# Routed experts of pairs 0 to 2 on tokens sorted by expert, in 128-row blocks behind the last pair's dense batches

## The chip, the cores and the metric

One Trainium2 chip, one NeuronCore of it. The time is device microseconds for one execution of the program on that core; the number compared is the median of several runs. The rows quoted below come from one profiled execution, whose own span is given beside the runs.

## The reference

A pre-norm decoder layer on 8 batches of 128 tokens with 256 channels, all in f32. Self attention has 16 heads and a causal window (64), cross attention 16 heads of 8 channels with a mask, and the feed-forward part is a mixture of eight routed experts, two per token, and one shared expert. Cut to what matters here:

```
x = x + attn(layernorm(x))
x = x + xattn(layernorm(x), ctx_2048, mask, mask)
xf = layernorm(x).reshape(1024, 256)
scores = sigmoid(xf @ gate_w.T)                       # 1024 x 8
sel = top_k(scores + expert_bias, 2).indices          # two experts of eight per token
for each token t, each e in sel[t]:
    r = xf[t] * scores[t, e]                          # scaled ahead of the expert
    routed[t] += (silu(r @ w1[e].T) * (r @ w3[e].T)) @ w2[e].T
shared = (silu(xf @ sw1.T) * (xf @ sw3.T)) @ sw2.T
out = x + routed + shared
```

A dense evaluation computes every expert for every token and weights it with a gate that is zero for six of eight; a sorted one gathers each expert's tokens first.

## The kernel before, in words

The kernel is one hand-written program for each engine: TensorE (PE), VectorE (DVE), ScalarE (ACT), GpSimd (POOL) and the DMA queue of SP. Each engine runs its instructions in the order of the text and they meet at semaphores; no scheduler moves anything, so a table in the text (JOBS, LAST_JOBS, FIRST_JOBS) sets the order.

The 8 batches go as four pairs of two (256 tokens). `body(i)` is one turn of a software pipeline over the pairs. First nine steps: self attention's exponentials of pair i+1, cross attention's maxima of pair i's first batch, projections of pair i+2. Then a loop over k in which TensorE works through the nine dense experts of pair i−1 (`ORDER`: the shared one first), mixed with small cross work; then the list `JOBS`, which holds the cross exponentials of the first batch and the rest of the maxima of the second; then `second_batch(i)`, cross attention's exponentials of the second batch beside self attention's maxima of pair i+2.

An expert step is `expert_up` (L958: four matmuls of 128x256, into two halves u1 and u3) and `expert_down` (L992: two matmuls, which accumulate over the experts). Between them DVE multiplies u with the gate (L1890, from g_bc, a broadcast copy of the gates that goes through device memory), ACT takes tanh (L1347), POOL multiplies (L1573) and DVE finishes h (L1899). In the rows an f32 matmul counts as two instructions and a transpose as one, so x8 of L958 is one `expert_up`.

Names for cross attention: L808 scores for the maxima, L1831 the DVE maximum (8 units a batch, 128x1024 each), L1737 to L1740 the maxima's split into parts, L817 their transposes, L851 the scores for the exponentials, L1311 the ACT exponential (8 units a batch), L873 the values, L738 and L763 self attention's output projection and the cross query. L721 and L728 turn attention outputs; routing, which ranks the eight experts of a token by comparison, is L1909 to L1922.

Pair 0 has no experts to mix in yet: there the jobs are `FIRST_JOBS`, maxima and exponentials interleaved unit by unit. The last pair's cross attention is mixed with pair 2's experts (`LAST_JOBS`), and its own two batches follow one at a time as dense turns (TURN0, TURN1; L958 with 128x128, L992), with the gates spread by transposes (L977, `gates_spread`). Each finished pair is added into xr and stored.

## Time and profile before

| | us |
|---|---|
| median of 3 runs | 389.93 |
| lowest, highest | 387.1, 390.07 |
| span of the profiled execution | 387.9 |
| PE busy in it | 317.4 (82%) |
| DVE, ACT, POOL busy | 239.2, 145.6, 102.4 |

The profiled execution is one run of the program with the hardware profiler on; its span runs from the first instruction to the last. It lies 2.0 below the median of the runs. A share of busy time is a mean over stages that are bound by different engines, so the stages are read one by one.

### The profile page before, as it was taken

Reading aid. Unit: us, or ns where it says so; the run is one execution under the profiler, and the core shown is the slowest. Engines: PE = TensorE matmul, PEld = TensorE weight load, DVE = VectorE, ACT = ScalarE, POOL = GpSimd, SP = SyncE. Lnnn points to the kernel's source line nnn. Section 1 sums busy time; section 2 is a strip of 40 time slices with the busy share of each in tenths; the row PEclk is TensorE's granted clock in tenths of the full one; section 3 lists DMA queues with packets and bytes.
Section 4 is the critical chain, followed back from the end, with each engine's and each line's share of the span. In section 5 each row is a group of like instructions: output and inputs, shape, how many; then the busy total and the mean of one; then the engine's idle time right before and its main releaser. Section 6 shows DMA issues by size and latency. Waiting matters only on the chain.

```text
span 387.9 us, 6638 instructions
## 1 busy us (share of the span) xinstructions
PE 317.4 (82%) x2516; PEld 203.9 (53%) x2535; DVE 239.2 (62%) x495; ACT 145.6 (38%) x234; POOL 102.4 (26%) x122
## 2 busy tenths in 40 slices
PE   2849787695669898999798799997874879979986
PEld 1746364452324465787333357873323647646875
DVE  6648446398756668678826657588366446542755
ACT  1122561343356434322485242224751223355221
POOL 5573423333120321463102102431010011200322
PEclk9995999999889999899999689999996869999999
DMA  7172814643665000745300003403000200000000
GB/s 230 30 184 61 205 43 85 185 166 85 181 160 167 3 2 17 212 114 140 93 4 3 2 2 113 135 15 96 4 0 2 98 13 3 3 29 3 0 15 14
DMA packets 30827, 28.27 MB, mean 73 GB/s; under 512 B 5932, under 2 KB 28172, under 8 KB 30668
## 3 DMA queue, kind: packets, MB, share of 16 engines
q1 hardware_dynamic: 28246, 26.83, 24.8%
q10 hardware_dynamic: 2550, 1.02, 1.1%
q8 instruction: 20, 0.33, 0.4%
q14 instruction: 11, 0.09, 0.1%
HBM read 13.63 MB, written 1.34 MB: 39 GB/s over the span
## 4 chain that ended last, share of the span: by engine, by line
PE 55%; DVE 13%; ACT 9%; SPq 8%; issue 7%; DMA 6%; POOL 2%; DVEq 0%; POOLq 0%
PE ps L958 16%; PE ps L992 7%; PE ps L873 5%; DVE max L1831 5%; ACT prob L1311 4%; PE ps L620 4%; PE ps L808 3%; PE ps L851 3%; SPq L463 3%; PE ps L664 2%; PE ps L705 2%; SPq L441 2%; PE ps L692 2%; PE ps L660 2%; PE ps L688 1%
## 5 line engine op out<-in xcount | busy, mean ns | idle before, releaser
L1831 DVE TENSOR_REDUCE max<-ps 128x4 f32<-128x1024 f32 x64 | 77.3, 1220 | 36.4 <-PE ps L808 36.3
L1311 ACT ACTIVATE prob<-ps 128x1024 f32<-128x1024 f32 x64 | 63.8, 1026 | 50.4 <-PE ps L851 50.2
L958 PE MATMUL ps<-xn1T,w_sb 128*128 128x256 f32 (+1 forms) x360 | 75.6, 357 | 4.7 <-DVE u L1890 2.5
L958 PEld LDWEIGHTS ps<-xn1T,w_sb 128*128 128x128 f32 x360 | 60.9, 200 | 14.7 <-DVE u L1890 3.3
L1573 POOL TENSOR_TENSOR u_times_u<-u 128x256 f32<-128x256 f32 (+1 forms) x45 | 29.4, 652 | 100.0 <-DVE u L1890 59.5
L992 PE MATMUL ps<-w_sb,hT 128*128 128x256 f32 x144 | 39.8, 395 | 4.3 <-DVE hT L1899 4.3
L873 PE MATMUL ps<-prob,v 128*32 128x256 f32 x512 | 38.8, 391 | 4.2 <-ACT prob L1311 4.0
L1769 DVE TENSOR_REDUCE max<-ps 128x4 f32<-128x512 f32 x32 | 21.5, 687 | 18.9 <-PE ps L664 18.9
L1347 ACT ACTIVATE tanh_u<-u 128x256 f32<-128x256 f32 (+1 forms) x45 | 16.6, 372 | 42.2 <-DVE u L1890 37.6
L1284 ACT ACTIVATE prob<-ps 128x512 f32<-128x512 f32 x32 | 19.0, 598 | 34.2 <-PE ps L692 34.2
L1890 DVE TENSOR_TENSOR u<-ps,g_bc 128x512 f32<-128x512 f32 (+1 forms) x40 | 23.2, 579 | 13.4 <-PE ps L958 8.5
L992 PEld LDWEIGHTS ps<-w_sb,hT 128*128 128x128 f32 x144 | 24.5, 190 | 12.3 <-DVE hT L1899 7.4
L1899 DVE SCALAR_TENSOR_TENSOR hT<-tanh_u,u_times_u 128x256 f32<-128x256 f32 (+1 forms) x45 | 21.6, 482 | 5.5 <-PE ps L992 2.3
L1559 POOL TENSOR_TENSOR v<-v2t,m_col 128x128 f32<-128x128 f32 x16 | 5.9, 401 | 63.7 <-PE ps L873 63.7
L1544 POOL TENSOR_TENSOR rstd<-var_eps,minus_half 128x2 f32<-128x2 f32 x13 | 9.1, 701 | 47.1 <-DVE var_eps L1703 47.1
L873 PEld LDWEIGHTS ps<-prob,v 128*32 128x32 f32 x512 | 11.3, 109 | 18.5 <-ACT prob L1311 8.6
L620 PE MATMUL ps<-xn1T,wqkv_sb 128*128 128x256 f32 x64 | 18.0, 437 | 0.7 <-ACT xn1T L1246 0.7
L808 PE MATMUL ps<-stack_0k,stack_0q 64*128 64x256 bf16 x128 | 13.4, 297 | 5.0 <-DVE max L1831 3.9
L664 PE MATMUL ps<-stack_k,stack_q 96*128 96x128 bf16 x96 | 11.3, 250 | 6.0 <-DMA stack_k<-parts 5.0
L1588 POOL TENSOR_TENSOR qk<-qk,parts 128x512 f32<-128x512 f32 x8 | 9.3, 1164 | 25.7 <-ACT parts L1324 20.9
L620 PEld LDWEIGHTS ps<-xn1T,wqkv_sb 128*128 128x128 f32 x64 | 13.7, 220 | 4.1 <-ACT xn1T L1246 1.1
L851 PE MATMUL ps<-stack_1q,stack_1k 64*128 64x256 bf16 x128 | 12.6, 275 | 3.9 <-ACT prob L1311 1.6
(142 smaller groups left out, 462.7 us busy)
## 6 DMA issues: line engine op xcount, KB each, us to landing
g_bc<-d_gates SPq DMA_DIRECT2D x12, 256.0 KB, 3.9
stack_q<-parts SPq DMA_DIRECT2D x18, 128.0 KB, 2.4
stack_1q<-parts SPq DMA_DIRECT2D x18, 128.0 KB, 2.5
stack_1k<-parts SPq DMA_DIRECT2D x18, 128.0 KB, 2.4
stack_k<-parts SPq DMA_DIRECT2D x15, 128.0 KB, 2.6
stack_0k<-parts SPq DMA_DIRECT2D x12, 128.0 KB, 3.1
stack_0q<-parts SPq DMA_DIRECT2D x12, 128.0 KB, 2.5
w_sb<-in_w SPq DMA_DIRECT2D x1, 1536.0 KB, 8.0
```

The source lines that it names most:

```text
L620: mm = pe.matmul(ps[:, (UP1, UP0)[n], D * t:D * (t + 1)], wqkv_sb[:, k, D * n + P * t:D * n + P * (t + 1)], xn1T[:, k, :], start=(k == 0), ...
L808: mm = pe.matmul(ps[:, PAIR_BANKS[pair] + half, D * t:D * (t + 1)], stack2[p][0][rows, u, a, P * t:P * (t + 1)], stack2[p][1][rows, u, a, ...
L851: mm = pe.matmul(ps[:, PAIR_BANKS[pair] + half, D * t:D * (t + 1)], stack2[p][1][rows, u, a, P * t:P * (t + 1)], stack2[p][0][rows, u, a, ...
L873: mm = pe.matmul(ps[32 * n:32 * n + 32, PV, D * (g // 2):D * (g // 2 + 1)], windows[:, first:first + 32], prob[:, h % 8, D * t:D * (t + 1) ...
L958: mm = pe.matmul(ps[:, banks_of(i, batches).up[n % 2], D * w + cols.start:D * w + cols.stop], w13_sb[:, e, k, w, :], xn3T[:, k, cols], sta ...
L992: mm = pe.matmul(ps[:, banks_of(i, batches).down, D * a:D * (a + 1)], hT[:, n % 2, P * a:P * (a + 1)], w2_sb[:, e, :], start=(n == 0 and a ...
L1311: act.activation(prob[:, 2 * (u % 4):2 * (u % 4) + 2, :], ps[:, bank:bank + 2, :], ACT.Exp).then_inc(exp2, 1)
L1573: nc.gpsimd.tensor_tensor(u_times_u3[:, n % 2, cols], u13[:, n % 2, 0, cols], u13[:, n % 2, 1, cols], ALU.mult).then_inc(wu_ready, 1)
L1769: v.tensor_reduce(max1[:, a, h0:h0 + 4], ps[:, self_bank(j, c), :].rearrange("p (g s) -> p g s", g=4), AX.X, ALU.max).then_inc(max1_done, 1)
L1831: v.tensor_reduce(max2[:, a].rearrange("p t (j u) -> p j t u", j=2)[:, :, :, u], ps[:, bank:bank + 2, :].rearrange("p j (t s) -> p j t s", ...
L1890: ins = v.tensor_tensor(u13[:, n % 2, :, cols], src, gate_row.broadcast_to([P, 2, cols.stop - cols.start]), ALU.mult)
L1899: v.scalar_tensor_tensor(hT[:, n % 2, cols], tanh_u[:, n % 2, cols], 1.0, u_times_u3[:, n % 2, cols], ALU.add, ALU.mult).then_inc(h_ready, 1)
```

## The change

Pairs 0 to 2 lose their 27 dense expert steps and the gate broadcast through device memory. What stands in their place:

- **Shared expert, per pair.** `shared_project` makes the shared expert's two halves and the eight gate logits in one pass (four matmuls, N = 264, tokens on the partitions), `shared_turn` transposes the hidden layer, `shared_project_down` finishes it, `shared_add` adds it to the residual.
- **Jobs.** All of pairs 0 to 2 now run the list FIRST_JOBS behind the nine steps; the last pair has a new LAST_JOBS of one entry per job.
- **Routing.** DVE's `prep_rank` and `prep_scale` rank the experts of a pair and write each token's row twice, scaled with the weight of its first and of its second expert. For pair 0 this stands in `second_batch(1)`, for pair 1 in `second_batch(2)`, for pair 2 in LAST_JOBS. There, `count_tokens` (PE) and `sort_tokens` (DVE, 17 short linked operations) give each of the 1536 rows its place in a buffer of 19 blocks of 128 rows, each block of one expert, and each block its weight offset.
- **Scatter.** ACT's queue fills the buffer d_sorted in device memory (three copies, 2432 rows of 1 KB, from x) behind `second_batch(0)`; POOL issues 12 indirect scatters of 128 rows each, once the index is ready.
- **Tail.** Behind TURN1's last matmul, PE loads 19 offsets into registers and runs `sorted_experts`: ten steps of two blocks, each four transposes, four up-matmuls at a register's column, two transposes and two down-matmuls. SP loads the rows in five chunks and stores the results in five; when all are stored, POOL issues 12 indirect gathers, DVE's `combine` adds them to xr, and three pairs are stored.

The diff, cut to its core:

```
-JOBS = (("exp", 0, 0), ("max", 4, 1), ("exp", 1, 2), ("max", 5, 0), ("exp", 2, 1), ("max", 6, 2), ("exp", 3, 0),
-        ("max", 7, 1), ("exp", 4, 1), ("exp", 5, 0), ("exp", 6, 1), ("exp", 7, 0))
...
-                if has_experts:
-                    expert_up(f, 0)
-                    experts_gates(f)
-                    expert_up(f, 1)
-                for k in range(E + 2):
-                    if has_experts and k + 2 <= E:
-                        expert_up(f, k + 2)
...
-                    if has_experts and k > 0:
-                        expert_down(f, k - 1)
...
+SORTED = PAIRS - 1
+TILES, RANKS = 2 * SORTED, 2
+GROUP = TILES * P * RANKS
+BLOCKS = (GROUP + E * (P - 1)) // P
+DUOS = (BLOCKS + 1) // 2
+CHUNK = 4
+SHARED = 2 * P * E
...
+LAST_JOBS = (("max", 0, 1, ("max", 8)), ("max", 1, 0, None), ("max", 2, 1, ("max", 9)), ("exp", 0, 0, ("max", 10)),
+             ("max", 3, 1, ("max", 11)), ("exp", 1, 0, ("exp", 1)), ("max", 4, 1, ("max", 12)), ("exp", 2, 2, None),
+             ("max", 5, 1, ("max", 13)), ("exp", 3, 0, ("exp", 2)), ("max", 6, 1, ("max", 14)),
+             ("exp", 4, 2, ("exp", 3)), ("max", 7, 1, ("max", 15)), ("exp", 5, 0, ("exp", 4)), ("turn", 1, 0, None),
+             ("exp", 6, 2, ("exp", 5)), ("exp", 7, 0, ("exp", 6)))
...
+            def sorted_load(c):
+                if c == 0:
+                    sp.wait_ge(scattered, 16 * RANKS * TILES)
+                last = min(CHUNK * (c + 1), BLOCKS)
+                sp.dma_start(token_rows[c // 2][:, CHUNK * (c % 2):CHUNK * (c % 2) + last - CHUNK * c],
+                             d_sorted[P * CHUNK * c:P * last].rearrange("(g p) d -> p g d", p=P)).then_inc(sorted_ld[c], 16)
+            def outputs_store(c):
+                last = min(CHUNK * (c + 1), BLOCKS)
+                sp.wait_ge(sp_out, (last + 1) // 2)
+                sp.dma_start(d_outputs[P * CHUNK * c:P * last].rearrange("(g p) d -> p g d", p=P),
+                             token_rows[c // 2][:, CHUNK * (c % 2):CHUNK * (c % 2) + last - CHUNK * c]
+                             ).then_inc(outputs_st, 16)
...
+            def shared_project(f):
+                pe.wait_ge(xT3_sb, f + 1)
+                if f == 0:
+                    pe.wait_ge(ld_experts, 16 * 4)
+                    pe.wait_ge(ld_gate, 16 * 3)
+                if f < SORTED - 1:
+                    pe.wait_ge(attn_ready, 2 * (f + 2) + 1)
+                for a in range(2):
+                    for k in range(KT):
+                        mm = pe.matmul(ps[:, shared_bank(f) + a, 0:2 * P + E], xn1T[:, k, P * a:P * (a + 1)],
+                                       w13_sb[:, k, SHARED:SHARED + 2 * P + E], start=(k == 0), stop=(k == KT - 1))
+                mm.then_inc(token_up, 1)
+            def shared_turn(f):
...
+            def count_tokens():
...
+                sel = sel_all[:].rearrange("p e m -> p (e m)")
+                for n in range(2):
+                    mm = pe.matmul(ps[:, SEL, P * n:P * n + E * TILES], order_sb[:, n, :], sel, start=True, stop=True)
+                mm.then_inc(counts, 1)
...
+            def sorted_turn(q):
+                for g in duo(q):
+                    pe.wait_ge(sorted_ld[g // CHUNK], 16)
+                wait(pe, sp_tokens, q)
+                for g in duo(q):
+                    for k in range(KT):
+                        mm = pe.transpose(ps[:, TURN_BANK, D * (g % 2) + P * k:D * (g % 2) + P * (k + 1)],
+                                          token_row(g)[:, P * k:P * (k + 1)], id_f[:])
+                mm.then_inc(sp_turned, 1)
+            def sorted_up(q, offsets):
+                pe.wait_ge(sp_tokens, q + 1)
+                wait(pe, token_h, SORTED + q - 1)
+                if q < 2:
+                    pe.wait_ge(u_ready, 2 * (E + 1))
+                for g in duo(q):
+                    for k in range(KT):
+                        mm = pe.matmul(ps[:, UP_BANKS[q % 2], D * (g % 2):D * (g % 2 + 1)],
+                                       sortedT[:, q % 2, D * (g % 2) + P * k:D * (g % 2) + P * (k + 1)],
+                                       w13_sb[:, k, bass.ds(offsets[g], 2 * P)], start=(k == 0), stop=(k == KT - 1),
+                                       skip_group_check=True)
+                mm.then_inc(token_up, 1)
...
+            def sorted_down(q, offsets):
+                pe.wait_ge(token_hT, SORTED + q + 1)
+                if q == 0:
+                    pe.wait_ge(spread_sb, 4)
+                wait(pe, sp_out, q)
+                for g in duo(q):
+                    mm = pe.matmul(ps[:, DOWN_BANK, D * (g % 2):D * (g % 2 + 1)], hT[:, q % 2, P * (g % 2):P * (g % 2 + 1)],
+                                   w2_sb[:, bass.ds(offsets[g], D)], start=True, stop=True)
+                mm.then_inc(token_down, 1)
+            def sorted_experts():
+                pe.wait_ge(offset_ready, 1)
+                _, offsets = nc.values_load_multi_w_load_instructions(
+                    offset[0:1, 0:BLOCKS], engines=[mybir.EngineType.PE], min_val=0, max_val=SHARED,
+                    skip_runtime_bounds_check_because="a count of at most eight experts, times the columns of one")
+                for n in range(DUOS + 2):
+                    if n < DUOS:
+                        sorted_turn(n)
+                    if n > 1:
+                        sorted_turn_hidden(n - 2)
+                    if 0 < n <= DUOS:
+                        sorted_up(n - 1, offsets)
+                    if n > 1:
+                        sorted_down(n - 2, offsets)
...
+                shared_project(f)
+                cross_turn_max(i, 0)
+                cross_project_keys(j)
+                cross_project_values(j)
+                self_by_depth(j, 1)
+                shared_turn(f)
+                shared_project_down(f)
+                jobs(i)
+                second_batch(i, True, has_next)
...
+            prep_turn(SORTED - 1)
+            shared_project(SORTED - 1)
...
+                if (kind, u) == ("max", 2):
+                    shared_turn(SORTED - 1)
+                if (kind, u) == ("exp", 1):
+                    shared_project_down(SORTED - 1)
+                    count_tokens()
...
+            sorted_experts()
...
+            tokens = x.rearrange("b s d -> (b s) d")
+            for first in range(0, BLOCKS * P, B * P):
+                n = min(B * P, BLOCKS * P - first)
+                act.dma_start(d_sorted[first:first + n], tokens[0:n]).then_inc(sorted_fill, 16)
...
+            pool.wait_ge(index_ready, 1)
+            pool.wait_ge(sorted_fill, 16 * ((BLOCKS * P + B * P - 1) // (B * P)))
+            for f in range(SORTED):
+                pool.wait_ge(scaled_ready, f + 1)
+                for n in range(4):
+                    scatter(f, n)
+            inverse_deviation(2, TURN0)
...
+            pool.wait_ge(outputs_st, 16 * len(sorted_ld))
+            for f in range(SORTED):
+                for n in range(4):
+                    gather(f, n)
...
+            def prep_rank(f):
+                dve.wait_ge(ez_ready, f + 1)
+                if f == 0:
+                    dve.wait_ge(ld_gate, 16 * 3)
+                own = rank_all[:, 2 * f:2 * f + 2]
+                rank_links(own, BOTH)
+                v.tensor_scalar(sel_all[:, :, 2 * f:2 * f + 2].rearrange("p e m -> p m e"), own, float(RANKS), None, ALU.is_lt
+                                ).then_inc(sel_ready, 1)
+                for r in range(RANKS):
+                    ins = v.scalar_tensor_tensor(top[:, r, 2 * f:2 * f + 2], own, float(r), score[:], ALU.is_equal, ALU.mult)
+                steps.link(ins)
+                steps.link(v.tensor_reduce(weight[:], top[:, :, 2 * f:2 * f + 2], AX.X, ALU.add))
+            def prep_scale(f):
+                if f == 0:
+                    dve.wait_ge(parts1_ready, PAIRS - 1)
+                elif f == SORTED - 1:
+                    dve.wait_ge(stack1_ld, N_STACK1 * PAIRS)
+                for r in range(RANKS):
+                    for a in range(2):
+                        ins = v.tensor_scalar(scaled[f][:, 2 * r + a], xn3[:, a, :], weight[:, r, a:a + 1], None, ALU.mult)
...
+            def sort_tokens():
...
+                dve.wait_ge(counts, 1)
+                steps.link(v.tensor_tensor_scan(upto, seg, tally, 0.0, ALU.mult, ALU.add))
+                steps.link(v.tensor_scalar(room[:], upto[:, TILES - 1::TILES], float(P - 1), None, ALU.add))
...
+                v.tensor_copy(index[:], chosen).then_inc(index_ready, 1)
+                steps.link(v.tensor_tensor(past, ends[0:1, :].rearrange("p (o e) -> p o e", o=1).broadcast_to([1, BLOCKS, E]),
+                                          starts.rearrange("p (b o) -> p b o", o=1).broadcast_to([1, BLOCKS, E]), ALU.is_le))
+                steps.link(v.tensor_reduce(owner, past, AX.X, ALU.add))
+                v.tensor_scalar(offset[:], owner, float(2 * P), None, ALU.mult).then_inc(offset_ready, 1)
...
+            def combine(f):
+                dve.wait_ge(gathered[f], 64)
+                for n in range(4):
+                    part = xr[:, f, n % 2, :]
+                    ins = v.tensor_tensor(part, part, back_row(4 * f + n), ALU.add)
+                    if n == 1:
+                        steps.link(ins)
+                ins.then_inc(x3_ready, 1)
...
+                        if i > 0 and c == 1:
+                            prep_rank(i - 1)
+                            prep_scale(i - 1)
...
+            def jobs(i):
+                for kind, u, pair, free in FIRST_JOBS:
+                    if kind == "max":
+                        cross_max(i, 1, u, pair)
+                        if i > 0 and u == 1:
+                            shared_add(i - 1)
...
+                    if u == 0:
+                        prep_rank(SORTED - 1)
+                    if u == 1:
+                        shared_hidden(SORTED - 1)
+                        prep_scale(SORTED - 1)
+                    if u == 2:
+                        shared_add(SORTED - 1)
+                        sort_tokens()
...
+            for n in range(DUOS + 1):
+                if n < DUOS:
+                    sorted_tokens(n)
+                if n > 0:
+                    sorted_hidden(n - 1)
+            for f in range(SORTED):
+                combine(f)
```

What that does to the order of instructions is shown at three places. The first is TensorE's row at pair 1 just behind the nine steps. Before (w_sb holds the experts' weights, xn1T the transposed tokens, id_f an identity):

```order
L721 MATMUL ps<-id_f,o 128x128 x4
L958 MATMUL ps<-xn1T,w_sb 128x256 x4
L965 MATMUL ps<-id_f,gates 8x128 x2
L958 MATMUL ps<-xn1T,w_sb 128x256 x8
L817 MATMUL ps<-id_b,mparts 128x128 x2
L747 MATMUL ps<-ctx_sb,wx_sb 128x256 x2
L755 MATMUL ps<-wx_sb,ctx_sb 128x128 x4
L728 MATMUL ps<-id_f,o1n 128x128 x2
L958 MATMUL ps<-xn1T,w_sb 128x256 x4
L992 MATMUL ps<-w_sb,hT 128x256 x2
L958 MATMUL ps<-xn1T,w_sb 128x256 x4
```

and now (stack_1k and stack_1q are the cross keys and queries, L856 the scores for the maxima, L887 those for the exponentials, L963 the shared expert with the gate columns):

```order
L770 MATMUL ps<-id_f,o 128x128 x4
L963 MATMUL ps<-w_sb,xn1T 128x264 x4
L865 MATMUL ps<-id_b,mparts 128x128 x2
L797 MATMUL ps<-ctx_sb,wx_sb 128x256 x2
L805 MATMUL ps<-wx_sb,ctx_sb 128x128 x4
L777 MATMUL ps<-id_f,o1n 128x128 x2
L970 MATMUL ps<-id_f,u_times_u 128x128 x2
L976 MATMUL ps<-w_sb,hT 128x256 x2
L856 MATMUL ps<-stack_1k,stack_1q 128x256 x12
L887 MATMUL ps<-stack_1q,stack_1k 128x256 x4
L856 MATMUL ps<-stack_1k,stack_1q 128x256 x4
L788 MATMUL ps<-wout_sb,attnT 128x256 x4
```

The expert steps between the cross work are gone, one wide pass and four small matmuls stand in their place, and the maxima's scores that were spread over the later expert steps follow at once.

The second place is TensorE's end. Before, the program ended behind the last `expert_down` of TURN1:

```order
L992 MATMUL ps<-w_sb,hT 128x256
L958 MATMUL ps<-xn1T,w_sb 128x128 x4
L992 MATMUL ps<-w_sb,hT 128x256
L958 MATMUL ps<-xn1T,w_sb 128x128 x4
L992 MATMUL ps<-w_sb,hT 128x256 x4
L171 UNCONDITIONAL_BRANCH
```

Now ten steps follow, of which one is shown (the first line turns two blocks' rows, L1016 turns the hidden layer of the step before the last; each ISA or REGISTER_ALU line works out an address from a register):

```order
L996 MATMUL ps<-id_f,stack_0q 128x128 x4
L1016 MATMUL ps<-id_f,u_times_u 128x128 x2
L1007 ISA
L1007 MATMUL ps<-w_sb,qk 128x256
L1007 ISA
L1007 MATMUL ps<-w_sb,qk 128x256
L1007 ISA
L1007 MATMUL ps<-w_sb,qk 128x256
L1007 ISA
L1007 MATMUL ps<-w_sb,qk 128x256
L1026 REGISTER_ALU
L1026 MATMUL ps<-w_sb,hT 128x256
```

All of it is added behind the last dense matmul. The third place is POOL's end. Before (L1573 multiplies hidden layers, L1544 takes an inverse deviation):

```order
L1559 TENSOR_TENSOR v<-v2t,m_col 128x16x8 x4
L1544 TENSOR_TENSOR rstd<-var_eps,minus_half 128x2
L1573 TENSOR_TENSOR u_times_u<-u 128x256 x9
L1544 TENSOR_TENSOR rstd<-var_eps,minus_half 128x2
L1573 TENSOR_TENSOR u_times_u<-u 128x128 x4
L1544 TENSOR_TENSOR rstd<-var_eps,minus_half 128x2
L1573 TENSOR_TENSOR u_times_u<-u 128x128 x14
```

and now (L1682 and L1651 are those two; qk, swapped and parts are the buffers that hold the scaled rows of pairs 0, 1 and 2, stack_q and stack_k those that take the gathered ones):

```order
L1651 TENSOR_TENSOR rstd<-var_eps,minus_half 128x2
L1687 DMA d_sorted<-qk,index 2432x256 x4
L1687 DMA d_sorted<-swapped,index 2432x256 x4
L1687 DMA d_sorted<-parts,index 2432x256 x4
L1651 TENSOR_TENSOR rstd<-var_eps,minus_half 128x2
L1682 TENSOR_TENSOR u_times_u<-u 128x128 x4
L1651 TENSOR_TENSOR rstd<-var_eps,minus_half 128x2
L1682 TENSOR_TENSOR u_times_u<-u 128x128 x14
L1693 DMA stack_q<-d_outputs,index 128x256 x8
L1693 DMA stack_k<-d_outputs,index 128x256 x4
```

The 12 scatters stand ahead of the inverse deviation of the last pair's first batch, and the 12 gathers behind everything.

## Rows read from the trace of the kernel before

**Rows 1.** The page's first part: busy us, share of the span, instructions.
```profile
PE 317.4 (82%) x2516; PEld 203.9 (53%) x2535; DVE 239.2 (62%) x495; ACT 145.6 (38%) x234; POOL 102.4 (26%) x122
```
**Rows 2.** Windows: PE, PEld, DVE, ACT, POOL busy (x count); clock, DMA share, GB/s.
```profile
94.00:117.60 23.60, 15.86 (x144) 7.25 (x142) 14.59 (x28) 10.78 (x14) 5.85 (x5) 0.86 0.55 146
153.20:187.30 34.10, 32.94 (x154) 25.71 (x154) 26.15 (x50) 8.02 (x17) 16.50 (x16) 0.95 0.57 152
187.30:198.70 11.40, 8.79 (x115) 2.96 (x114) 6.16 (x9) 8.06 (x9) 0.00 (x0) 1.00 0.12 37
231.90:276.40 44.50, 40.07 (x268) 27.52 (x268) 29.73 (x59) 14.95 (x25) 12.29 (x14) 1.00 0.27 79
300.00:355.00 55.00, 48.69 (x357) 30.73 (x354) 26.09 (x58) 21.10 (x31) 7.46 (x10) 0.90 0.08 26
```
**Rows 3.** The chain that ended last: start us, us, what; one expert step.
```profile
172.04 0.86 PE ps L992 x4
172.91 1.73 PE ps L958 x8
```
**Rows 4.** Timeline, PE, pairs 0 and 1: start us, us, [idle before <-releaser].
```profile
97.72 2.80 PE L738 MATMUL ps<-wout_sb,attnT 128*128 128x256 f32 x8
113.17 0.29 PE L817 MATMUL ps<-id_b,mparts 128*128 128x128 bf16 x2 [1.42 <-DVE mparts L1740]
117.69 0.39 PE L851 MATMUL ps<-stack_0q,stack_0k 64*128 64x256 bf16 x4 [0.29 <-DMA stack_0q<-mT]
151.53 0.60 PE L721 MATMUL ps<-id_f,o 128*128 128x128 f32 x4
160.94 0.28 PE L817 MATMUL ps<-id_b,mparts 128*128 128x128 bf16 x2
163.14 1.99 PE L958 MATMUL ps<-xn1T,w_sb 128*128 128x256 f32 x8
167.56 1.89 PE L738 MATMUL ps<-wout_sb,attnT 128*128 128x256 f32 x8
```
**Rows 5.** Timeline, DVE, pair 0's jobs.
```profile
94.59 4.62 DVE L1831 TENSOR_REDUCE max<-ps 128x4 f32<-128x1024 f32 x4 [0.86 <-PE ps L808]
100.55 0.69 DVE L1792 TENSOR_TENSOR xr<-ps,x_in 128x512 f32<-128x512 f32 x1 [1.35 <-PE ps L738]
105.72 1.23 DVE L1831 TENSOR_REDUCE max<-ps 128x4 f32<-128x1024 f32 x1 [0.49 <-PE ps L808]
```
**Rows 6.** Timeline, DVE, first and last of the eight linked operations of a pair's routing.
```profile
299.85 0.17 DVE L1909 TENSOR_SCALAR den<-ez 128x16 f32<-128x16 f32 x1 [2.02 <-ACT ez L1339]
...
301.74 0.29 DVE L1922 TENSOR_REDUCE rank<-above 128x16 f32<-128x128 f32 x1
```
**Rows 7.** Timeline, PE and SP, the last pair's dense turns and the last store.
```profile
354.99 1.04 PE L977 MATMUL ps<-id_f,gates 128*128 128x128 f32 x8
384.14 1.13 PE L992 MATMUL ps<-w_sb,hT 128*128 128x256 f32 x4 [0.33 <-DVE hT L1899]
385.76 0.33 SPq L479 DMA_DIRECT2D out<-xr  x1
```
**Rows 8.** Groups by line and form: xcount | busy us, mean ns | idle before, releaser.
```profile
L1863 DVE TENSOR_TENSOR xr<-xr,ps 128x256 f32<-128x256 f32 x8 | 3.3, 418 | 6.5 <-PE ps L902 6.5
L1584 POOL TENSOR_TENSOR parts<-qk,parts 128x1024 bf16<-128x1024 f32 x3 | 6.4, 2128 | 5.1 <-ACT parts L1271 3.2 <-DVE mparts L1740 1.9
L1544 POOL TENSOR_TENSOR rstd<-var_eps,minus_half 128x2 f32<-128x2 f32 x13 | 9.1, 701 | 47.1 <-DVE var_eps L1703 47.1
L1311 ACT ACTIVATE prob<-ps 128x1024 f32<-128x1024 f32 x64 | 63.8, 1026 | 50.4 <-PE ps L851 50.2
```
**Rows 9.** DMA issues: xcount, KB each, median us from issue to landing.
```profile
stack_q<-parts SPq DMA_DIRECT2D x18, 128.0 KB, 2.4
...
w_sb<-in_w SPq DMA_DIRECT2D x1, 1536.0 KB, 8.0
```
**Rows 10.** Timeline, ACT's queue issuing a DMA; PE waiting behind ACT's copy.
```profile
1.22 0.48 ACTq L1417 DMA_DIRECT2D sin_sb<-in_sin  x1
...
131.34 0.63 PE L602 MATMUL ps<-id_f,xn 128*128 128x128 f32 x4 [0.49 <-ACT o L1316]
```

1061 lines of the change are left out of this document (512 added, 549 removed).

## The prediction

> **What bounds the kernel now.** I read the busy shares first. TensorE works 82% of the span and the next engine, DVE, 62% [rows 1], so TensorE's own work is the first thing to count. Then the windows, since the share is a mean: in pair 1's expert stretch TensorE is busy 32.94 of 34.10 us, in the stretch behind it only 8.79 of 11.40, in pair 0's jobs, which have no experts mixed in, 15.86 of 23.60 [rows 2]. This is what the reader is to see: the expert steps are the filler that keeps TensorE busy while cross attention waits for DVE and ACT. Without them the same cross work leaves TensorE a third idle. Last the chain of waits: in the expert stretches it runs over TensorE alone, 0.86 and 1.73 in turn [rows 3], so an expert step costs 2.59 there and DVE, POOL and ACT are hidden.
>
> **What is removed.** 27 steps x 2.59 = 70 us of TensorE. The shared expert comes back per pair as a pass of 264 columns (1.73 x 264/256 = 1.8), two transposes (half of the 0.60 that four take [rows 4], 0.3) and two down-matmuls (0.86): 2.9, three times 8.8. So TensorE loses 61 us ahead of the tail. How much of that leaves the span is decided stage by stage.
>
> **Pair 1.** Before, from the end of its last turn in the nine steps (151.53 + 0.60 = 152.1 [rows 4]) to the second batch at 198.7 [rows 2]: 46.6. After, the same stretch is two parts. First the shared pass 1.8, maxima's transposes with keys and values (160.94 to 163.14, 2.2 [rows 4]), shared turn and down 1.2, and about 0.8 of waits for the hidden layer: 6.0. Then the jobs in pair 0's order. Their length I take from pair 0 itself: from the first maximum on DVE at 94.59 [rows 5] to the transposes of the parts at 113.17 is 18.6, and from there to the first score of the second batch, which waits for a DMA, at 117.69, another 4.5 [rows 4]. That list now also holds `shared_add` on DVE (0.69, like the other 128x512 addition from PSUM [rows 5]), and self attention's projection at full clock takes 1.89 in place of 2.80 [rows 4]: 18.6 + 4.5 + 0.7 − 0.9 = 22.9. Bounds: 18.5, if the DMA's 4.5 finds cover, and 25, if the list starts with DVE late. So 6.0 + 22.9 = 28.9, a gain of 17.7. Against it stands the new routing on DVE in the middle of `second_batch(1)`: eight linked operations (299.85 to 302.03, 2.2 [rows 6]), some 0.8 for weights, four scalings of 128x256 (0.42 each by the nearest such row [rows 8], 1.7): 4.7 of DVE. Self attention's maxima stand behind it on DVE, and TensorE waits for their banks; it is two banks ahead, which covers two maxima's time, 2.5. I take 2.0 lost, bounds 0 and 4.7. Net gain 15.7.
>
> **Pair 2.** 231.9 to 276.4 is 44.5 now [rows 2]; after 28.9, a gain of 15.6. Its `second_batch` has no next pair to cover the routing of pair 1, so I take 2.9 of 4.7 lost: 12.7.
>
> **Last pair.** Routing of pair 2 starts at 299.85 [rows 6]; now the logits come out of the wide pass (1.8 in place of small matmuls of about 0.6), so 301.1. From there DVE is the chain: eight maxima at 1.23 (9.8), routing and weights 3.0, two operations for the shared hidden layer 1.1, scalings 1.7, one addition 0.7, 17 sort links at 0.2 (0.17 for a small one [rows 6]) 3.4, parts 0.9: 20.6. Between maxima DVE waits 0.49 for TensorE [rows 5], seven times 3.4. That gives 325.1. Then 4.5 as at pair 0 to the first score of the second batch, eight exponentials at 1.03 [rows 8] with 1.6 of lead and values: 339.4; score, logits and routing 3.3: 342.7. The gates' spread (L977) stands at 354.99 now [rows 7]: a gain of 12.3.
>
> **The fill.** Three DMA issues on ACT's queue at 0.48 each stand ahead of the copy for which TensorE waits at 131.34 already [rows 10], so none of 1.4 is hidden: 1.5 lost, bounds 0 and 3 (the copies move 2.5 MB, and the stack loads of pair 1 share the DMA engines with them, of which 0.57 are busy [rows 2]).
>
> Dense end: 384.14 + 1.13 = 385.3 now [rows 7], minus 15.7, 12.7 and 12.3, plus 1.5: **346.1**. With all bounds the gain of 39.2 lies between 31 and 48.
>
> **The tail, which nothing covers.**
> - Register loads. No row shows one. Below 0 is excluded, since they are new instructions on the engine that leads; bounds 0 (TensorE's sequencer runs ahead under the last matmuls) and 19 x 0.19 = 3.6 (19 single steps of the smallest kind of operation shown, 0.17 [rows 6]). I take 2.0.
> - The sorted pass. One step: four transposes 0.60, four up 1.73, two transposes 0.30, two down 0.86 = 3.5. Of twelve turns of the loop eight are full, 28; the first two fill (0.6, a copy, then 2.3: 3.6), the last two drain (2.0, then the whole chain tanh, products, transposes, copy, down, eviction: 3.6): 37.2, with some waits of 0.33 like those of the dense turns [rows 7] **38**. Bounds 36 and 46 (0.8 more per step, if the chain over ACT and DVE doesn't fit between).
> - Eviction and store of the last chunk: 0.6 + 2.4 for a DMA of that size [rows 9] = 3.0.
> - The 12 gathers, each 128 rows, on POOL. No row shows an indirect DMA. The nearest ones: a DMA's issue costs its queue 0.48 [rows 10], POOL's smallest operation 0.70, its largest 2.13 [rows 8]. I take an operation plus an issue, 1.2, since the index is short: 12 x 1.2 + 2.4 landing = **16.8**; bounds 8.0 (the transfer alone, as one load of 1536 KB [rows 9]) and 12 x 2.13 + 2.4 = 28.
> - `combine` of the last pair: four additions at 0.42 [rows 8] 1.7; the store 0.33 and its landing, to the span's end, 2.5 [rows 7].
>
> 346.1 + 2 + 38 + 3.0 + 16.8 + 1.7 + 2.5 = 410.1. The profiled execution's own span was 387.9, 2.1 behind the issue of the last store [rows 7], and the median of the runs lies 2.0 above that span, so **412.1**.
>
> The Trainium skill's page "Runtime: NRT & Kernel Launch", section "Instruction fetch mechanics", puts a register load at about 200 ns per register. By it the loads would be 19 x 0.2 = 3.8, an estimate, and the sum 413.9; no run here shows one so far.
>
> The scatter I cost at nothing: the index is there after three maxima with the routing, the shared expert's operations and the sort (301.1 + 13.6 + 1.5 of waits = 316), 12 x 1.2 = 14.4 on POOL end at 330.5, and the inverse deviation of the last pair's first batch, which is queued behind them, is wanted some 6 us into the second batch's exponentials, at 336. Cover ends at 1.67 each; at 2.13 it costs 5.5.
>
> **Rivals.**
> 1. *Cheap gathers.* POOL only hands over, and the DMA engines' time counts: 12 x 128 KB = 1536 KB, which one load moved in 8.0 [rows 9], in place of 16.8: 412.1 − 8.8 = **403**. For it: a DMA of 128 KB needs only 2.4. Against: a gather has an address for each row, and POOL's smallest operation is already 0.70. The skill's page "DMA: Bandwidth & Descriptors", section "Anatomy of one DMA — SWDGE (gpsimd) path", speaks for this case: it calls descriptor generation small and puts most of a fixed 2 us into the write's receipt.
> 2. *Dear indirect DMAs.* 2.13 each: gathers +11.2, scatters +5.5: **429**. For it: POOL's 128x1024 operation takes that, and a gather has as many rows as that has partitions.
> 3. *The other side: TensorE's share holds.* If the stages without experts kept TensorE at 82%, as the mean has it, the dense end would be (317.4 − 61)/0.82 = 313, and with the tail's 64 and the 2.0 the time **379**. It decides from a dense end of 324 on (388 minus 64), a gain of 61 in place of 39; with the last pair's 12 that asks each job list to run in 12 in place of 22.9. Against it: its eight maxima alone are 9.8 on DVE and its eight exponentials 8.2 on ACT, and pair 0 ran the list with TensorE at 67% [rows 2].
> 4. *A pass bound by its hand-overs*, 46 in place of 38: 420, inside my own range.
>
> **How the numbers follow.** A measurement of this kernel can hardly tell 1%, 3.9 us, from no change. The forecast, 403 to 424 by the terms' bounds mixed, has 0.62; cheap gathers 0.14; dear ones 0.14; the other side 0.06; the rest, 0.04, is cheap gathers with short job lists (403 − 9 = 394). From 396 to 430 no more than 2 in 10 is left out. Faster by over 1% is the other side and a little: 0.07. Within 1%: 0.05. Slower: 0.88.
>
> **What would show it.** In the changed profile: the last dense matmul near 346 (right if 337 to 354), TensorE at two thirds in the job lists of pairs 1 and 2, with DVE's maxima as what it waits for; second batches a few us longer with TensorE waiting for DVE's routing; the pass near 3.6 a step; POOL issuing 12 gathers over 14 us while every other engine is idle. I am wrong if the dense end comes before 324, if gathers take under 0.5 each, or if the pass runs into the dense turns.

## The result, and the profile after

The changed kernel takes 417.16 us (median; 416.55 to 418.44) where the one before took 389.61 beside it: a ratio of 1.0714, 95% interval 1.0666 to 1.0761, 27.5 us slower. Forecast were 412 and a range of 396 to 430. Its profiled execution has a span of 414.7, and the median of the runs lies 2.5 above it. From here on, medians, ranges and ratios leave out the three runs (one each of three kernels) that were over 1.5% slower than the fastest run of their kernel.

The busy shares of the page, to be read beside [rows 1]:

```profile
PE 299.5 (72%) x2396; PEld 179.4 (43%) x2396; DVE 238.3 (57%) x524; ACT 149.0 (36%) x240; POOL 105.5 (25%) x120
```

TensorE lost only 18 us of work and 10 points of its share; no other engine gained much. Windows of the changed kernel: the jobs of pairs 1 and 2, the last pair's first part, the sorted pass, and what follows it (columns as in [rows 2]):

```profile
163.60:187.00 23.40, 16.44 (x145) 6.82 (x144) 13.93 (x23) 10.27 (x13) 7.24 (x6) 0.78 0.51 138
224.40:247.40 23.00, 15.26 (x143) 6.67 (x142) 13.93 (x23) 9.94 (x12) 4.72 (x5) 0.85 0.30 79
250.00:300.00 50.00, 29.57 (x226) 13.09 (x222) 33.80 (x84) 13.83 (x18) 7.34 (x11) 0.66 0.03 12
351.30:390.60 39.30, 35.55 (x171) 28.29 (x171) 14.62 (x30) 12.63 (x30) 0.00 (x0) 0.96 0.17 58
390.60:414.70 24.10, 0.00 (x0) 0.00 (x0) 4.56 (x12) 0.37 (x1) 11.71 (x12) 0.58 0.37 114
```

The first two lines are the job lists: TensorE is busy 70% and 66%, close to pair 0's 67% [rows 2], and they last 23.4 and 23.0 where 22.9 was forecast. The last line is the price: 24 us in which TensorE does nothing and POOL works half the time. Where each stage begins is read from single rows of TensorE's timeline. Before (start, duration; the first scores of the second batches of pairs 1 and 2, the turn of pair 2's tokens, and the first dense up of the last pair):

```profile
198.74 0.39 PE L851 MATMUL ps<-stack_1q,stack_1k 64*128 64x256 bf16 x4
...
276.45 0.39 PE L851 MATMUL ps<-stack_0q,stack_0k 64*128 64x256 bf16 x4
...
295.96 1.08 PE L921 MATMUL ps<-id_f,xn 128*128 128x128 f32 x4 [3.60 <-DVE xn L1706]
...
353.99 1.16 PE L958 MATMUL ps<-xn1T,w_sb 128*128 128x128 f32 x8
```

After, the same places, with the last turn ahead of each pair's stretch (L770, which was L721), the last dense matmul, and then the pass:

```profile
155.05 0.66 PE L770 MATMUL ps<-id_f,o 128*128 128x128 f32 x4
...
186.99 0.39 PE L887 MATMUL ps<-stack_1q,stack_1k 64*128 64x256 bf16 x4
...
217.94 0.66 PE L770 MATMUL ps<-id_f,o 128*128 128x128 f32 x4
...
247.42 0.39 PE L887 MATMUL ps<-stack_0q,stack_0k 64*128 64x256 bf16 x4
...
272.47 1.09 PE L949 MATMUL ps<-id_f,xn 128*128 128x128 f32 x4 [3.14 <-DVE xn L1819]
...
317.64 1.16 PE L1081 MATMUL ps<-xn1T,w_sb 128*128 128x128 f32 x8 [0.27 <-ACT ez L1461]
...
348.87 1.13 PE L1107 MATMUL ps<-w_sb,hT 128*128 128x256 f32 x4 [0.33 <-DVE hT L1997]
351.29 0.63 PE L996 MATMUL ps<-id_f,stack_0q 128*128 128x128 f32 x4 [1.29 <-issue]
...
353.26 3.52 PE L1007 MATMUL ps<-w_sb,qk 128*128 x8
...
361.06 0.60 PE L996 MATMUL ps<-id_f,stack_0q 128*128 128x128 f32 x4
...
364.63 0.60 PE L996 MATMUL ps<-id_f,stack_0k 128*128 128x128 f32 x4
...
389.89 0.67 PE L1026 MATMUL ps<-w_sb,hT 128*128 x2 [0.46 <-ACT hT L1444]
```

From such starts (the turn of pair 2 stood at 231.23 before, the end of the second batch of pair 1 at 211.09 before and 200.85 after):

| stage | before | after | change | forecast |
|---|---|---|---|---|
| up to pair 1's last turn | 151.5 | 155.1 | +3.5 | +1.5 |
| pair 1 to its second batch | 47.2 | 31.9 | −15.3 | −17.7 |
| its second batch | 12.4 | 13.9 | +1.5 | +2.0 |
| nine steps of pair 2 | 20.1 | 17.1 | −3.0 | 0 |
| pair 2 to its second batch | 45.2 | 29.5 | −15.7 | −15.6 |
| from there to the turn of its tokens | 19.5 | 25.1 | +5.5 | +2.9 |
| last pair to its first dense up | 58.0 | 45.2 | −12.9 | −12.3 |
| dense turns to their end | 31.3 | 32.4 | +1.1 | 0 |
| **dense end** | 385.3 | 350.0 | **−35.3** | −39.2 |
| behind it | 2.6 | 64.7 | **+62.1** | +61.4 |

The 64.7 are 1.3 to the first transposes (2.0 forecast), 39.3 for the pass (38), 3.1 to the first gather (3.0), 16.9 for the gathers (16.8), 4.1 for additions and store (4.2). The gathers on POOL, and DVE's last additions:

```profile
393.68 1.06 POOL L1693 DMA_INDIRECT stack_q<-d_outputs,index  x1 [45.02 <-DMA d_outputs<-o]
395.05 0.96 POOL L1693 DMA_INDIRECT stack_q<-d_outputs,index  x1 [0.30 <-issue]
...
407.80 0.95 POOL L1693 DMA_INDIRECT stack_k<-d_outputs,index  x1 [0.30 <-issue]
```
```profile
410.58 1.56 DVE L2109 TENSOR_TENSOR xr<-xr,stack_k 128x256 f32<-128x256 f32 x4 [3.57 <-DMA stack_k<-d_outputs,index]
```

Most gathers occupy POOL for 0.95 and the next one begins 0.30 later, which is 1.25 apiece; a few take up to 1.09, and the twelve together 15.1. From the start of the last to the addition that waited for it are 2.78.

### The profile page after: what moved, and what is told of

It is laid out like the page before. It is cut to its first block, busy times and chain, and to the rows that moved or that the text cites. A ratio compares the mean times of both kernels' runs of the same rounds, so it can differ in the third digit from the quotient of the medians.

```text
span 414.7 us, 6416 instructions
## 1 busy us (share of the span) xinstructions
PE 299.5 (72%) x2396; PEld 179.4 (43%) x2396; DVE 238.3 (57%) x524; ACT 149.0 (36%) x240; POOL 105.5 (25%) x120
## 4 chain that ended last, share of the span: by engine, by line
PE 41%; DVE 23%; issue 17%; ACT 6%; POOL 5%; DMA 5%; SPq 2%; ACTq 0%; POOLq 0%; DVEq 0%
DVE max L1934 9%; PE ps L909 6%; PE ps L856 4%; PE ps L1081 4%; PE ps L669 3%; PE ps L887 3%; ACT prob L1390 2%; PE ps L709 2%; PE ps L737 2%; PE ps L754 2%; POOL stack_q L1693 2%; PE ps L680 2%; PE ps L713 1%; PE ps L813 1%; PE ps L1107 1%
## 5 line engine op out<-in xcount | busy, mean ns | idle before, releaser
L909 PE MATMUL ps<-prob,v 128*32 128x256 f32 x512 | 45.5, 442 | 5.2 <-ACT prob L1390 5.0
L856 PE MATMUL ps<-stack_1k,stack_1q 64*128 64x256 bf16 x128 | 14.2, 311 | 16.7 <-DVE max L1934 14.7
L1651 POOL TENSOR_TENSOR rstd<-var_eps,minus_half 128x2 f32<-128x2 f32 x13 | 9.2, 704 | 47.0 <-DVE var_eps L1816 47.0
L1007 PE MATMUL ps<-w_sb,qk 128*128 x76 | 19.9, 407 | 0.0
L1693 POOL DMA_INDIRECT stack_q<-d_outputs,index x8 | 7.8, 972 | 47.2 <-DMA d_outputs<-o 45.0
L1081 PE MATMUL ps<-xn1T,w_sb 128*128 128x128 f32 x144 | 18.8, 278 | 1.0 <-DVE u L1986 0.5
L856 PE MATMUL ps<-stack_0k,stack_0q 64*128 64x256 bf16 x128 | 13.8, 307 | 7.8 <-DVE max L1934 7.6
L1081 PEld LDWEIGHTS ps<-xn1T,w_sb 128*128 128x128 f32 x144 | 17.6, 192 | 2.2 <-DVE u L1986 0.9
L709 PE MATMUL ps<-keep_sb,id_b 128*128 128x512 bf16 x32 | 14.2, 442 | 6.0 <-DMA stack_k<-parts 4.2
L1666 POOL TENSOR_TENSOR v<-v2t,m_col 128x128 f32<-128x128 f32 x16 | 5.9, 396 | 47.2 <-PE ps L909 47.2
L737 PE MATMUL ps<-keep_sb,id_b 128*128 128x512 bf16 x32 | 12.8, 399 | 5.9 <-DMA stack_q<-mT 3.1
L2101 DVE SCALAR_TENSOR_TENSOR u_times_u<-tanh_u,ps 128x256 f32<-128x256 f32 (+1 forms) x10 | 4.1, 408 | 21.3 <-ACT tanh_u L1434 21.3
L856 PEld LDWEIGHTS ps<-stack_1k,stack_1q 64*128 64x128 bf16 x128 | 4.0, 98 | 27.7 <-DVE max L1934 21.3
L1007 PEld LDWEIGHTS ps<-w_sb,qk 128*128 128x128 f32 x76 | 14.5, 201 | 1.9
L754 PE MATMUL ps<-prob,v 128*32 128x128 f32 x256 | 14.1, 293 | 1.0 <-ACT prob L1363 0.6
```

The costliest lines, as they stand in the source:

```text
L709: pe.matmul(bank, id_b[:], keep_sb[:, 0].rearrange("p g s -> p (g s)"), start=True, stop=False, skip_group_check=True)
L737: pe.matmul(bank, id_b[:], keep_sb[:, 1].rearrange("p g s -> p (g s)"), start=True, stop=False, skip_group_check=True)
L754: mm = pe.matmul(ps[32 * n:32 * n + 32, DOWN, P * g:P * (g + 1)], v1[:, j % 2, a, 4 * g + n, :], prob1[:, c % 2, P * n:P * (n + 1)], start ...
L856: mm = pe.matmul(ps[:, PAIR_BANKS[pair] + half, D * t:D * (t + 1)], stack2[p][0][rows, u, a, P * t:P * (t + 1)], stack2[p][1][rows, u, a, ...
L909: mm = pe.matmul(ps[32 * n:32 * n + 32, PV, D * (g // 2):D * (g // 2 + 1)], windows[:, first:first + 32], prob[:, h % 8, D * t:D * (t + 1) ...
L1007: mm = pe.matmul(ps[:, UP_BANKS[q % 2], D * (g % 2):D * (g % 2 + 1)], sortedT[:, q % 2, D * (g % 2) + P * k:D * (g % 2) + P * (k + 1)], w1 ...
```

## The experiments

**The tail left out.** Edit, in all engines: the pass, its loads and stores, the gathers and the additions.

```
-            sorted_experts()
...
-                if n < DUOS:
-                    sorted_tokens(n)
...
-                    gather(f, n)
```

> The sorted pass, its loads and stores, the gathers and the combining additions are left out, so the routed experts of pairs 0 to 2 are missing from the output; routing, sort, fill and scatters stay. Theory (the stages ahead of the tail gained what the trace of the change shows, and the tail is added to them with nothing in common): the dense end stays at 350 in the trace and one store of 2.6 follows, span 352.6, time about 355, that is 62 below the changed kernel and 34 below the one before. Rival (part of the dense stages' time hangs on the tail, for instance on transfers or buffers it prepares): the dense end comes more than 3 us before 350.

Measured: 354.45 (352.71 to 356.04), ratio to the kernel before 0.9087, interval 0.9047 to 0.9128. That is 62.7 below the changed kernel, and the table has 62.1 for what was added behind the dense end. So the tail is an addend, as the theory has it, and by the times nothing ahead of it hangs on it; the stages themselves are not read from this run.

**The gathers left out.**

```
-            pool.wait_ge(outputs_st, 16 * len(sorted_ld))
-            for f in range(SORTED):
-                for n in range(4):
-                    gather(f, n)
```

> The 12 gathers and the combining additions are left out (the routed experts of pairs 0 to 2 are missing from the output); the pass and the stores of its results stay, and the pairs are stored behind them. Theory (POOL's issue of 12 indirect DMAs is the chain, 1.25 each, 15.1, plus 2.8 of landing and 0.8 of additions): 417.2 - 18 = about 399. Rival (POOL only hands over, the transfers' time counts, which the stores behind them would then show in their place): above 405.

Measured: 402.53 (402.12 to 403.46), 14.6 below the changed kernel, between the two numbers. The rows of that kernel settle it: its last pass matmul and the stores of the pairs.

```profile
392.75 0.67 PE L1027 MATMUL ps<-w_sb,hT 128*128 x2 [0.46 <-ACT hT L1445]
```
```profile
396.28 1.44 SPq L532 DMA_DIRECT2D out<-xr  x3
```

From the end of the pass (393.4) to the span's end at 400.4 are 7.0, where the changed kernel has 24.1: 17.1 less, close to the theory's 18. That the time fell by less is the dense end, which stood 2.9 later in that execution, ahead of anything the edit touches.

**Constant columns.**

```
-                _, offsets = nc.values_load_multi_w_load_instructions(
-                    offset[0:1, 0:BLOCKS], engines=[mybir.EngineType.PE], min_val=0, max_val=SHARED,
...
+                offsets = [2 * P * (E * g // BLOCKS) for g in range(BLOCKS)]
```

> The 19 offsets are constants in place of registers (each block then uses an expert by its number, not the one of its tokens). Theory (the loads cost the 1.29 us of issue ahead of the first transposes, and addresses from registers nothing): -1.3, about 416. Rival by the 200 ns per register that the notes state: -3.8, about 413.4. Second rival (the address work between the matmuls slows each step): the step falls below 3.5 from 3.57 and the time by 2 or more.

Measured: 416.04 (412.14 to 417.28), 1.1 less, as the theory has it; but the runs spread over 5, so that the times alone exclude neither rival, and the rows have to decide. In the trace the first transposes follow the last dense matmul at once:

```profile
350.72 1.13 PE L1105 MATMUL ps<-w_sb,hT 128*128 128x256 f32 x4 [0.34 <-DVE hT L1995]
351.68 0.60 PE L996 MATMUL ps<-id_f,stack_0q 128*128 128x128 f32 x4
...
353.62 1.89 PE L1007 MATMUL ps<-w_sb,qk 128*128 128x256 f32 x8
...
388.32 0.70 PE L1026 MATMUL ps<-w_sb,hT 128*128 128x256 f32 x2 [0.38 <-ACT hT L1442]
```

The 1.29 of issue are gone, and the pass takes 37.3 in place of 39.3. Of these 2.0 the full steps account for little (3.55 from one step's transposes to the next one's, 359.77 to 363.32, in place of 3.57). 1.6 is in the first up-matmuls, 1.89 here and 3.52 in the changed kernel. That is the granted clock, not the address: with the register loads in place, the kernel with the later fill (below) ran the same matmuls in 1.89. Of the six kernels whose loads stand behind the dense turns, the other five took 3.13 to 3.58 for them. So the loads hold TensorE up for 1.3, and the pause mostly costs the clock behind it, another 1.2 to 1.7. These 1.3 are the idle time that is seen; how much of the loads ran under the last dense matmuls, no row shows.

**The fill on SP's queue.**

```
-                act.dma_start(d_sorted[first:first + n], tokens[0:n]).then_inc(sorted_fill, 16)
...
+                        sp.dma_start(d_sorted[first:first + n], tokens[0:n]).then_inc(sorted_fill, 16)
                     self_max(s)
```

> The three copies that fill the buffer are issued by SP's queue in its idle time behind the second pair's loads, in place of ACT's queue. Theory (TensorE waited for ACT's issues, 2.2 us): -2.0 to -2.5, about 415. Rival (ACT's copy wasn't what ended last, or the copies' transfers collide with the loads there as they did before): no change, 417.

Measured: 415.04 (414.58 to 419.77), 2.1 less, which is the theory's number but not clear of the spread of the runs; the rows show the cause. In the changed kernel ACT's queue issued from 131.13 for 2.16 and TensorE waited 2.49 for ACT's copy; with the fill moved it waits 0.48, as before [rows 10]. The projection behind it (wqkv_sb) ran mostly at half clock after that wait, 3.41, and takes 1.99 with the fill moved, as before. Of the two fences the first is the changed kernel.

```profile
134.12 0.63 PE L651 MATMUL ps<-id_f,xn 128*128 128x128 f32 x4 [2.49 <-ACT o L1395]
...
135.42 3.41 PE L680 MATMUL ps<-wqkv_sb,xn1T 128*128 128x256 f32 x8
```
```profile
133.08 0.63 PE L655 MATMUL ps<-id_f,xn 128*128 128x128 f32 x4 [0.48 <-ACT o L1399]
...
134.38 1.99 PE L684 MATMUL ps<-wqkv_sb,xn1T 128*128 128x256 f32 x8 [0.24 <-ACT xn1T L1329]
```

So the fill cost 2.0 of waiting and 1.4 of clock, 3.4 in these rows.

**Routing ahead of the second batch.**

```
                 cross_max_parts(i, 1)
+                if i > 0:
+                    prep_rank(i - 1)
+                    prep_scale(i - 1)
```

> The ranking and scaling on DVE of pairs 0 and 1 moves from the middle of the second batch to the end of the jobs ahead of it, where DVE has 5.6 and 6.7 idle. Theory (the 3.9 us of DVE held back the maxima and through their banks TensorE): -1.4 for pair 1 and -2.3 for pair 2, about 413.5. Rival (the second batch of pair 2 is bound by the DMA of the last pair's queries and by its exponentials): -1 or less, 416 or more.

Measured: 412.41 (410.76 to 412.76), 4.75 less. First score of each second batch, its end in pair 1 and the turn of tokens in pair 2:

```profile
185.93 0.39 PE L887 MATMUL ps<-stack_1q,stack_1k 64*128 64x256 bf16 x4
...
198.28 0.28 PE L722 MATMUL ps<-id_b,mparts 128*128 128x128 bf16 x2
...
246.02 0.39 PE L887 MATMUL ps<-stack_0q,stack_0k 64*128 64x256 bf16 x4
...
268.65 1.09 PE L949 MATMUL ps<-id_f,xn 128*128 128x128 f32 x4 [3.60 <-DVE xn L1819]
```

The second batch of pair 1 takes 12.4 in place of 13.9, as long as before the change, and the stretch of pair 2 22.6 in place of 25.1. These are the theory's 1.4 and 2.3. The 4.75 are more than their sum of 3.7; the profiled spans differ by 3.8. In that trace 1.2 is gained ahead of the edit and 1.2 lost in pair 2's nine steps, where more matmuls ran at half clock, so nothing beyond the 3.7 is shown to come from the edit.

**Idle matmuls for the clock.** Three times like this, with 8, 12 and 10:

```
             cross_max_scores(last, 0, 7, 1)
+            keep_busy(8, PV)
             prep_turn(SORTED - 1)
```

> 30 matmuls whose results nothing reads are added on TensorE at three idle places of the last pair (ahead of the turn of pair 2's tokens, of the shared hidden layer's turn, and behind the counts). Theory (the granted clock fell to 0.50 there since TensorE idled, so the wide pass took 3.89 in place of 1.96 and the shared down 2.07 in place of 1.13): the clock stays near 1.00 from 265 to 300 and the time falls by 2 to 4, to about 414. Rival (DVE alone sets these stages): the clock rises and the time stays at 417.

Measured: 415.56 (412.94 to 416.26), 1.6 less, which is short of the theory's 2 to 4 and not clear of the spread of the runs. The window from 265 to 300, of the changed kernel and then of this one:

```profile
265.00:300.00 35.00, 18.93 (x112) 9.24 (x108) 22.49 (x59) 6.88 (x11) 7.34 (x11) 0.57 0.04 16
```
```profile
265.00:300.00 35.00, 25.65 (x156) 11.62 (x158) 23.60 (x61) 7.40 (x11) 7.92 (x11) 0.76 0.05 20
```

and where it went:

```profile
271.24 3.19 PE L687 MATMUL ps<-keep_sb,id_b 128*128 128x512 bf16 x7 [0.34 <-issue]
274.23 1.06 PE L949 MATMUL ps<-id_f,xn 128*128 128x128 f32 x4
275.96 2.05 PE L963 MATMUL ps<-w_sb,xn1T 128*128 128x264 f32 x8 [0.68 <-ACT xn1T L1414]
...
287.21 2.07 PE L976 MATMUL ps<-w_sb,hT 128*128 128x256 f32 x4
```

The clock rose from 0.57 to 0.76 and the wide pass takes 2.05 in place of 3.89. The idle matmuls themselves ran at half clock (3.19 for seven), but the tokens' rows that the turn needs were finished only at 273.89, so they held it up by some 0.2 and no more. The shared down (2.07) still found the low clock, after waits of 2.57 and 1.21, so the second part of the theory, its return to 1.13, failed. From the turn of the tokens to the first dense up this kernel takes 43.5 in place of 45.2: the 1.7 gained are about what the wide pass gives.

**The pass first.** The sorted pass stands ahead of the dense turns, with the last turns of cross attention inside it, and the gathers between POOL's products:

```
+            sorted_experts()
             expert_up(TURN0, 0, FIRST)
...
+                if n == 3:
+                    pool.wait_ge(outputs_st, 16 * len(sorted_ld))
+                if 3 <= n < 15:
+                    gather((n - 3) // 4, (n - 3) % 4)
```

> The sorted pass stands ahead of the last pair's dense turns in place of behind them, and the 12 gathers are issued one behind each product on POOL from the fourth of the first dense turn on; the additions follow among the second turn's. Theory (the pass is TensorE's work and costs its 38 wherever it stands, but the stores, the gathers and the additions, 24 in all, are then covered by the dense turns): pass from 317 to 356, dense end about 388, one store behind it, time about 393. Rival (POOL's gathers of 1.25 stand between the products for which TensorE waits and delay the dense turns by most of their 15): 405 or more.

Measured: 394.73 (391.5 to 396.2), ratio 1.0152, interval 1.0109 to 1.0195: 22.4 of the 27.5 come back by the order alone, with the same work. POOL's rows show the gathers lying between the products, a pair mostly every 1.6 to 1.7. The two dense turns take 33.0 together, only 0.7 more than in the changed kernel. Near the end TensorE waits twice, and DVE's rows show for what: each time four additions stood ahead of the operation it needed.

```profile
358.40 1.06 POOL L1689 DMA_INDIRECT stack_q<-d_outputs,index  x1 [0.17 <-issue]
359.50 0.52 POOL L1678 TENSOR_TENSOR u_times_u<-u 128x128 f32<-128x128 f32 x1
```
```profile
379.01 1.16 PE L1088 MATMUL ps<-xn1T,w_sb 128*128 128x128 f32 x8 [1.60 <-DVE u L1982]
...
384.46 0.70 PE L1114 MATMUL ps<-w_sb,hT 128*128 128x256 f32 x2 [1.25 <-DVE hT L1993]
```
```profile
376.57 2.05 DVE L2105 TENSOR_TENSOR xr<-xr,stack_q 128x256 f32<-128x256 f32 x4
...
382.38 1.82 DVE L2105 TENSOR_TENSOR xr<-xr,stack_q 128x256 f32<-128x256 f32 x4
```

The rival, by which the gathers would delay the dense turns by most of their 15, falls with these rows.

**The pass first, and the three moves.**

```
+            offsets = load_offsets()
             for u in range(U + 2):
```

> As the kernel with the pass first, and the fill on SP's queue, the routing of pairs 0 and 1 at the end of their jobs in place of the second batch, and the register loads ahead of the second batch's exponentials. Theory: 393 - 2.2 - 3.7 - 1.3 = about 386, that is just below the kernel before. Rival (the parts overlap, or the second batches are bound elsewhere): 390 or more.

Measured: 391.04 (387.86 to 392.15), ratio 1.0041, interval 1.0004 to 1.0078: the rival by the number. The profiled execution shows two of the overlaps: the register loads had only changed their place (TensorE waits 1.57 ahead of the second batch, and runs at half clock behind it), and the dense turns took 34.3 in place of 32.4. Of these 1.9, 0.7 is there with the pass first alone, and the rest is the low clock behind a wait of 1.61 between the two turns: the second turn's first up-matmuls took 4.95 here and 3.74 there.

**More overlap.** On top of that: loads where TensorE waits for the sort, the second turn's routing inside the pass, one addition to a step, and 36 idle matmuls.

```
+                    if n == 6:
+                        experts_turn(TURN1, SECOND)
...
+                if k in (7, 8):
+                    expert_up(TURN1, k - 7, SECOND)
...
+                if 0 < k < 5:
+                    combine(0, k - 1)
```

> As the kernel with the pass first and all moves, and further: the register loads stand where TensorE waits for the sort anyway (-1.6, and the half clock behind them), the second dense turn's routing and gates are done inside the pass and its first up-matmuls ahead of the first turn's end (the gap between the turns, -3), the additions stand one to a step and end ahead of the last hidden layer (-1.4 and -1.8), and 36 idle matmuls hold the clock in the last pair (-1.6 as measured, or more with the longer second stretch). Theory: 391 - 9 = about 382, 2% below the kernel before. Rival (POOL, which has a gather of 1.25 beside each product of 0.46, sets the second dense turn at 1.7 a step whatever stands around it): 386 or more, no different from the kernel before.

> The same without the idle matmuls. Theory: 1.6 to 3 above that kernel, about 384. Rival (the idle matmuls only take time where TensorE is waited for): the same or below it.

Measured: 382.65 (379.27 to 383.9) with the idle matmuls, ratio to the kernel before 0.9802, interval 0.9759 to 0.9846; 384.61 without, 0.988, interval 0.983 to 0.993. Both beat the kernel before. The two intervals overlap, and of the two profiled executions the one without idle matmuls is the shorter (380.8 and 381.7), so their worth, 2 us by the medians, is not shown. The seam between the two dense turns and the last matmuls:

```profile
361.14 1.03 PE L1124 MATMUL ps<-w_sb,hT 128*128 128x256 f32 x4
362.00 1.05 PE L1098 MATMUL ps<-xn1T,w_sb 128*128 128x128 f32 x8
...
376.53 1.52 PE L1124 MATMUL ps<-w_sb,hT 128*128 128x256 f32 x4 [0.17 <-DVE hT L2002]
```

The first turn's last down and the second turn's up follow without a wait. POOL has one product and one gather in 1.7 from 355 on, as its rival had it, but it falls behind TensorE's 1.33 a step only slowly. DVE waits for its products from 368 on, 0.64 to 0.77 at a time. TensorE waits for DVE's h at 375.66 (0.74), and at 373.33 (0.60) for an operation of DVE's that stood behind two additions.

**Half the rows in a gather.**

```
-                    back_row(4 * f + n), None, d_outputs,
+                    back_row(4 * f + n)[0:HALF], None, d_outputs,
```

> The changed kernel with 12 gathers of 64 rows each, and additions of those alone (half of the tokens of pairs 0 to 2 miss their routed experts). Theory (POOL's time for a gather is a fixed price per indirect DMA): each still takes about 0.96, every 1.25, and the time stays at 416 to 417. Rival (the price is per row): about 0.5 each, every 0.8, and the time falls by 5 to 7, to about 411.

Measured: 415.63 (414.82 to 417.98), 1.5 less, which is not clear of the spread and far from the rival's 5 to 7. Groups of the gathers, of the changed kernel and of this one (count, busy, mean ns):

```profile
L1693 POOL DMA_INDIRECT stack_q<-d_outputs,index x8 | 7.8, 972 | 47.2 <-DMA d_outputs<-o 45.0 <-issue 2.1
```
```profile
L1693 POOL DMA_INDIRECT stack_q<-d_outputs,index x8 | 7.3, 915 | 47.2 <-DMA d_outputs<-o 45.1 <-issue 2.1
```

The means are 0.97 and 0.92 for 128 and 64 rows, with the same 0.30 between two gathers: POOL's price is one per indirect DMA and hardly one per row.

## Why the prediction was right

**The tail** was right: 64.7 for 64.0, with no term off by more than 1.3. Its largest uncertain one, the gathers with 16.8 between bounds of 8.0 and 28, measured 16.9. It was taken as POOL's smallest operation plus a DMA's issue for each, and the half-row run shows why a sum of that kind fits: the price is that of an instruction and not of its rows. That two prices of other operations, 0.70 and 0.48, came within 0.1 of the 1.25 is luck, as the wide bounds say. The rival of cheap gathers falls with the same rows, and with the kernel without gathers; so does the dear one. The Trainium skill's page "DMA: Bandwidth & Descriptors", section "Anatomy of one DMA — SWDGE (gpsimd) path", calls descriptor generation small beside a fixed 2 us. In these rows a gather lands 2.7 after its start, not far from that 2. But the landings overlap, and the 1.25 in which POOL can't begin the next one add up, so that twelve cost 15.1 on POOL.

**The register loads** held TensorE up for 1.3, inside the bounds of 0 and 3.6 and below the 2.0 taken. The Trainium skill's page "Runtime: NRT & Kernel Launch", section "Instruction fetch mechanics", gives about 200 ns per register, by which they would be 3.8, an estimate; the measurement decides. The pass behind them took 39.3 for 38, and 1.6 of it is the half clock after the pause, which the sum doesn't have. So the two terms miss in opposite ways, and their sum holds partly by luck.

**The dense stages** gained 35.3 of the 39.2 forecast. Pair 0's list as the template for pairs 1 and 2 held: counted as in the prediction, from DVE's first maximum to the second batch, it took 23.0 and 22.6 (from 163.99 and 224.79) for 22.9. Three terms were mis-sized.

The fill was taken at 1.5, three issues of 0.48. The three took 2.16, TensorE's wait grew by 2.0, and the half clock behind it cost another 1.4, by the run with the fill moved. The stage's 3.5 in the table has two more parts, which nearly cancel: 0.8 by which this execution was later already ahead of the fill, and the logits' own matmuls, which are gone (0.9).

Pair 1's stretch gained 2.4 less, since 8.3 lie between its last turn and the first maximum of its list (155.7 to 163.99) in place of 6.0; in pair 2 it is 6.3. The rows show where the 2.0 between the pairs went:

```profile
156.54 2.12 POOL L1700 TENSOR_TENSOR qk<-qk,parts 128x1024 f32<-128x1024 f32 x1 [4.83 <-ACT parts L1346]
```
```profile
156.91 1.79 DVE L1845 TENSOR_SCALAR mparts<-max 128x32 bf16<-128x32 f32 x1
```

This small operation of DVE takes 0.18 in pair 2 (at 218.76). Here it lay beside an operation of POOL and ended with it (158.70 and 158.66), and TensorE waited 1.75 for what follows it. In the kernel before, the two ended together as well (157.79 and 157.76), but TensorE had expert steps to run meanwhile. It is the same in the trace of every run; that POOL's operation is the cause was not tried by moving it.

From pair 2's second batch to its tokens 5.5 were lost in place of 2.9. 2.4 of it is the routing by experiment, near the forecast. The prediction missed the rest: TensorE's wait of 1.7 for the DMA of the last pair's queries ahead of 249.52, where the same scores before followed the second batch's first at once (276.68), and the half clock behind that wait, some 1.2. With the routing moved, 3.1 stay lost there.

Against these stand 3.0 gained in pair 2's nine steps, which no term had. The logits' matmuls (1.06 at 230.06 before) are gone from them. The rest goes with the clock: TensorE was granted half of it for 9.1 us of this stage before (216.2 to 225.3) and for 3.5 after (206.6 to 210.1). That differs from one execution to the next, 16.1 for the stage with constant columns and 18.3 with the routing early, neither of which changes its instructions; so some 2 of the 3.0 are luck.

The last pair's −12.9 for −12.3 is right in the sum and not in each part. The wide pass ran at half clock (3.89), and the routing began 7.4 behind the turn of the tokens in place of 5.1; from there to the gates' spread it took 39.8 in place of 41.6.

**The scatter at nothing** was right with room to spare: the index came at 293, the last scatter ended at 308.4, the inverse deviation behind it ran at 312.74.

**The other side** (TensorE keeps its share) would have needed a dense end before 324; it came at 350, and TensorE at 70% in the lists is why. The pass itself is nearly paid for: with its register loads it takes 40.6, and the dense end came 35.3 earlier, which leaves 5.3. The loss lies behind it, 24.1 in place of 2.6, which is 21.5 of the 26.8 between the two spans. The kernel with the pass first, where that latency lies beside the dense turns, gives 22.4 of the 27.5 back.

## What to carry to other kernels

Work that is moved to the end of an in-order program brings its whole latency with it: count what follows its last matmul (store, gathers, additions, store) ahead of the matmuls saved, and put independent work behind it, here the last batches, so that the latency lies beside something. Where filler is taken out of a stage, its new length is best read from a stage of the same kernel that already runs without it, and the waits that the filler had covered, for a transfer or for another engine, are to be looked for there. An engine that issues a row of small indirect DMAs is a serial resource, to be counted per instruction.

## What the runs showed of the hardware

An indirect DMA of 128 rows of 1 KB occupied POOL 0.97 and the next began 0.30 later; with 64 rows it was 0.92. A DVE operation of 128x32 that took 0.18 elsewhere took 1.79 beside a POOL operation of 128x1024 and ended with it. Loading 19 registers held TensorE up 1.3, and weights addressed by a register made a step 0.02 longer (3.57 and 3.55). TensorE's granted clock stood at 1.2 GHz, half of 2.4, in the last pair's stretch from 265 to 275, in which TensorE was busy 4.9 of 10 us and had paused for up to 3.1 at a time; the same wide pass took 3.89 there and 1.96 in pair 2. After the 1.3 of register loads and a second wait of 0.9 the first matmuls of the pass took 3.13 to 3.58 in five kernels and 1.89 in a sixth. The dense end, ahead of which the changed kernel and those with half the rows, constant columns and no gathers are the same, stood at 350.0, 350.1, 351.9 and 352.9.
